# Two-layer graph convolution on eight cores: the first tile's scale folded into its weights, the adjacency loaded between the halves of the first tile

## The chip, the cores and the metric

The kernel runs on the 8 cores of one Trainium2 chip. Each core works on 4 of the 32 samples, with its own copy of the adjacency and the biases, and no core waits for another. The time is the device time of the slowest core in microseconds (us).

## What is computed

For every sample, x (256 rows by 1024 nodes) is layer-normalized along its 1024 columns and clipped at zero, giving h. A graph is made from the column means of h, and two graph convolutions with the weight matrix `adj` (256 by 256) and biases follow; their result is added to x.

```python
def _layernorm(x, axis=-1, eps=1e-05):
    m = jnp.mean(x, axis=axis, keepdims=True)
    v = jnp.var(x, axis=axis, keepdims=True)
    return (x - m) / jnp.sqrt(v + eps)

def _gc(x, adj, W, b):
    deg = adj.sum(axis=2, keepdims=True)
    deg = jnp.where(deg == 0, jnp.ones_like(deg), deg)
    h = x @ W.T + b
    return jnp.einsum('bij,bjh->bih', adj / deg, h)

h = jnp.maximum(_layernorm(x, axis=-1), 0.0)
adj_g = _construct_adj(h, 8)          # graph from the column means of h
g = jax.nn.relu(_gc(jnp.swapaxes(h, 1, 2), adj_g, adj, b1))
x = x + jnp.swapaxes(_gc(g, adj_g, adj, b2), 1, 2)
```

## The kernel before

A core's 4 samples are 8 tiles (n, k): sample n = 0 to 3, row half k = 0 or 1, each 128 rows by 1024 columns, handled in the order (0,0), (0,1), (1,0), ... (3,1). Each engine runs its own hand-written list of steps in program order; semaphores tie the lists together, so a step that waits holds up everything behind it on its engine.

**Loads.** All go through the queue of SP (lines 341 to 352): the first tile in two column halves of 256 KB (L349, each with its own semaphore), then the adjacency, 256 KB (L350), then the seven other tiles, 512 KB each (L344).

**Normalization.** For each tile VectorE (DVE) takes statistics of both halves (`bn_part`, L809) and joins them (`bn_end`, L814); ScalarE (ACT) takes the square root (`std_dev`, L575); DVE inverts it (L822), refines it in three small steps (`newton_a`, `newton_b`, `newton_c`: L831, L836, L841) and makes the shift (L846); ACT then writes h = relu(x * rstd + shift) over the whole tile and its row sums (`h_tile`, L584). For tiles (1,0) and (1,1) the small steps run on GpSimd (POOL).

**Raw weights.** TensorE (PE) transposes `adj` into one PSUM bank (`weights_raw`, L1153) and DVE copies it to `w_raw` (`weights_raw_back`, L769). The products of sample 0 use `w_raw` (`gemm1_k0` and `gemm1_k1`, L1210). Before them PE runs 5 fill-in matmuls (`warm`, L1284). A scaled weight matrix, made later (L551, L1164, L557), serves the other samples. PE also sums the columns of h with a one-hot matrix (`colsum`, L1174), from which the hubs of the graph are ranked.

**Order on DVE at the start**, which matters most here:

```python
for hf in range(NH):
    bn_part(0, 0, hf)
bn_end(0, 0)
norm(0, 0)             # L822, L831, L836, L841, L846
weights_raw_back()     # L769
row_max()              # L774, reads adj
bn_part(0, 1, 0)       # first statistics of the second tile
```

After that come the statistics and small steps of the tiles (0,1) to (3,1) in a row, then the ranking, and late in the kernel the outputs (`output`, L965) with the flag of a fallback path, which is read by each engine at its end.

Of the kernel before, what the change touches and what calls it, by code (L numbers as in the profile page):

```python
# [7 lines left out]
def adjacency_gnn_kernel(nc, x, adj, b1, b2, out):  # L8
# [17 lines left out]
    ALU = mybir.AluOpType  # L26
# [3 lines left out]
    B, S, N = x.shape  # L30
# [25 lines left out]
    with ctx:  # L56
        def sb(name, shape, dt=F32):
            return ctx.enter_context(nc.sbuf_tensor(name, shape, dt))
# [23 lines left out]
        w_t = sb("w_t", [P, 2, KT, S], F16)  # L82
        ident = sb("ident", [P, P])
        onehot = sb("onehot", [P, 2 * 32])
        ramp = sb("ramp", [P, QUAD])
        ramp_t = sb("ramp_t", [P, QUAD])
        ones = sb("ones", [1, P])
# [76 lines left out]
        w_transposed = sem("w_transposed")  # L164
        w_ready = sem("w_ready")
        w_raw_transposed = sem("w_raw_transposed")
        w_raw_ready = sem("w_raw_ready")
        x_in = [[[sem(f"x_in{n}_{k}_{hf}") for hf in range(NH if (n, k) == TILES[0] else 1)] for k in range(KT)]
                for n in range(B)]
        s_fvset = sem("ranking_buffers_set")  # L170
# [27 lines left out]
        s_gemm1 = sem("gemm1_done")  # L198
        s_aside = sem_per_tile("product1_set_aside")
        s_g = sem_per_tile("g_ready")  # L200
        s_ghi = sem_per_tile("g_hi_ready")
        s_glo = sem_per_tile("g_lo_ready")
        s_gq = [sem(f"g_with_q_ready{k}") for k in range(KT)]
        s_u = [sem(f"hub_value_ready{n}") for n in range(B)]
        s_uchain = sem("dve_hub_value_chain")
# [112 lines left out]
        HUBS_OF_ACT = 4  # L318
        PRODUCT1_RAW = (0,)

        def product1_scale(n, m):
            return sc1_raw[:, 0:1] if n in PRODUCT1_RAW else sc1[:, m, 0:1]

# [17 lines left out]
        @block.sync  # L341
        def _(sp):
            def load(n, k):
                sp.dma_start(x_sb[:, n, k, :], x[n, k * P:(k + 1) * P, :]).then_inc(x_in[n][k][0], 16)  # L344

            n, k = TILES[0]
            for hf in range(NH):
                cols = slice(hf * HALF, (hf + 1) * HALF)
                sp.dma_start(x_sb[:, n, k, cols], x[n, k * P:(k + 1) * P, cols]).then_inc(x_in[n][k][hf], 16)  # L349
            sp.dma_start(adj_sb[:, :, :], adj.rearrange("(m p) s -> p m s", p=P)).then_inc(in_adj, 16)  # L350
            for tile in TILES[1:]:
                load(*tile)

            stores = 0
            for n in range(B):
                for m in range(KT):
                    parts = pieces(n, m)
                    stored = parts if n == B - 1 else [slice(0, N)]
                    for z, cols in enumerate(stored):

                        stores += 1
                        if (n, m) == LAST and z == len(stored) - 1:
                            continue
                        sp.wait_ge(s_o[n][m], z + 1 if len(stored) > 1 else len(parts))
                        sp.dma_start(out[n, m * P:(m + 1) * P, cols], result[:, n, m, cols]).then_inc(s_stored, 16)
            flag = read_flag(sp, "any_sp")

            def any_sp(n):

                sp.wait_ge(s_stored, 16 * stores)  # L370
                for k in range(KT):
# [12 lines left out]
        def _(pool):  # L384
            pool.memset(ident[:, :], 0.0).then_inc(s_cleared, 1)
            pool.memset(onehot[:, :], 0.0).then_inc(s_cleared, 1)
            pool.memset(eps_t[:, :], EPS * HS ** -2).then_inc(consts, 1)
            pool.memset(ones[:, :], 1.0).then_inc(consts, 1)
            pool.memset(rows_used[:, :], 0.0).then_inc(s_cleared, 1)
            pool.memset(flags[:, :], 0.0).then_inc(s_cleared, 1)  # L390
            pool.wait_ge(s_cleared, 4)
            pool.memset(onehot[:, 32:33], 1.0).then_inc(consts, 1)
            pool.memset(best1[:, :], FILLER).then_inc(s_fvset, 1)
            pool.memset(fv[:, N:N + 8], FILLER).then_inc(s_fvset, 1)
# [4 lines left out]
            def link(ins):  # L399

                steps[0] += 1
                ins.then_inc(s_pchain, 1)
                pool.wait_ge(s_pchain, steps[0])

            def norm(n, k):

# [93 lines left out]
            def add_bias2(n, m):  # L500
# [3 lines left out]
                pool.tensor_scalar(x_sb[:, n, m], x_sb[:, n, m], 1.0, b2_t[:, m:m + 1], ALU.mult, ALU.add  # L504
                                   ).then_inc(s_xb[n][m], 1)

            bound()
            add_bias2(0, 0)
            for tile in NORM_ON_POOL:
# [29 lines left out]
        def _(act):  # L539
# [32 lines left out]
            def std_dev(n, k):  # L572
# [2 lines left out]
                nc.scalar.activation(std[:, n, k:k + 1], meanvar[:, n, k, 1:2], ACT.Sqrt, bias=eps_t[:, 0:1],  # L575
                                     scale=HS ** -2).then_inc(s_std, 1)

            def h_tile(n, k):

                if (n, k) in NORM_ON_POOL:  # L580
                    act.wait_ge(s_norm_pool, NORM_ON_POOL.index((n, k)) + 1)
                else:
                    act.wait_ge(s_norm, NORM_ON_DVE.index((n, k)) + 1)
                nc.scalar.activation(h_f32[:, n, k], x_sb[:, n, k], ACT.Relu,  # L584
                                     bias=nmr[:, n, k:k + 1], scale=rstd[:, n, k:k + 1],
                                     accum_out=h_sum[:, k, n:n + 1]).then_inc(s_h[n][k], 1)
# [57 lines left out]
                                     bias=q8[:, n, m:m + 1]).then_inc(s_ghi[n][m], 1)  # L644

            std_dev(0, 0)
            h_tile(0, 0)
            std_dev(0, 1)
            weights_scaled()
            h_tile(0, 1)  # L650
# [62 lines left out]
        def _(dve):  # L713
# [28 lines left out]
            def identity():  # L742

                ci.link(V.memset(ramp[:, 0:1], 0.0))
                for w in (1, 2, 4, 8, 16):
                    ci.link(V.tensor_scalar(ramp[:, w:2 * w], ramp[:, 0:w], float(w), None, ALU.add))
                ci.link(V.transpose(ramp_t[:, :], ramp[:, :]))
                dve.wait_ge(s_cleared, 4)
# [17 lines left out]
            def weights_raw_back():  # L766

                dve.wait_ge(w_raw_transposed, 1)
                V.tensor_copy(w_raw[:, :, :].rearrange("p k s -> p (k s)"), ps_ring[2][:, 1]).then_inc(w_raw_ready, 1)  # L769

            def row_max():

# [61 lines left out]
            def newton_b(n, k):  # L834
                cn.reach()
                cn.mark(V.tensor_scalar(nrm[:, n, 2, k:k + 1], nrm[:, n, 1, k:k + 1], nrm[:, n, 0, k:k + 1],  # L836
                                        -0.5 * HS ** -2, ALU.mult, ALU.mult))

            def newton_c(n, k):
                cn.reach()  # L840
# [129 lines left out]
            for hf in range(NH):  # L970
                bn_part(0, 0, hf)
            bn_end(0, 0)
            norm(0, 0)
            weights_raw_back()
            row_max()
            bn_part(0, 1, 0)
            row_floor()
# [59 lines left out]
            flag_out()  # L1037
            output(2, 1)
            output(3, 0)
            output(3, 1)  # L1040
            dve.wait_ge(s_chain, c.n)

# [97 lines left out]
            when_flagged(dve, any_dve)  # L1140

        @block.tensor
        def _(pe):
# [3 lines left out]
            def weights_raw():  # L1147

                pe.wait_ge(in_adj, 16)
                for k in range(KT):  # L1150
                    for m in range(KT):
                        at = (k * KT + m) * P
                        ins = nc.tensor.transpose(ps_ring[2][:, 1, at:at + P], adj_sb[:, m, k * P:(k + 1) * P],  # L1153
                                                  ident[:, :])
                ins.then_inc(w_raw_transposed, 1)

            def weights():

                pe.wait_ge(s_wscaled, KT)
                pe.wait_ge(w_raw_ready, 1)  # L1160
                for k in range(KT):
                    for m in range(KT):
                        at = (k * KT + m) * P
                        ins = nc.tensor.transpose(ps_ring[2][:, 1, at:at + P], w_scaled[:, m, k * P:(k + 1) * P],  # L1164
                                                  ident[:, :])
                ins.then_inc(w_transposed, 1)

            def colsum(n, first=0, end=KT):

                for k in range(first, end):  # L1170
                    pe.wait_ge(s_h[n][k], 1)
                    for q in range(NQ):

                        ins = MM(ps_cs[QUAD * q:QUAD * (q + 1), 0:QW], onehot[:, QUAD - n:2 * QUAD - n],  # L1174
                                 h_f32[:, n, k, q * QW:(q + 1) * QW],
                                 start=(n == 0 and k == 0), stop=(n == B - 1 and k == KT - 1))
                if end == KT:
                    ins.then_inc(s_cs, 1)
# [14 lines left out]
            def gemm1(n, m, k):  # L1193
# [1 line left out]
                if k == 0:  # L1195
                    unit_free("gemm1", n, m)
                if n in PRODUCT1_RAW:
                    pe.wait_ge(w_raw_ready, 1)
# [158 lines left out]
```

## Time and profile before

| | us |
|---|---|
| median of 3 runs | 70.87 (70.86 to 70.98) |
| the profiled execution's own time | 70.64 |
| its span, slowest core (core 0) | 68.8 |
| spans of the other cores | 67.4 to 68.6 |
| PE busy on core 0 | 61.8 (90% of the span) |
| DVE busy on core 0 | 54.3 (79%) |
| ACT busy on core 0 | 46.0 (67%) |
| POOL busy on core 0 | 35.4 (51%) |

The span runs from the first to the last instruction of the slowest core; 1.84 us of the execution's time lie around it. Busy shares are averages over the whole span, and the start (before 14 us) looks different from the rest.

### The profile page before, as it was taken

The numbers are of one execution on the slowest core, as the hardware profiler recorded it, in microseconds if no ns is written. First come the engines' busy times: TensorE is split into PE (matmuls) and PEld (weight loads), VectorE is DVE, ScalarE is ACT, GpSimd is POOL, SyncE is SP. The second block draws the span as 40 slices with busy tenths as digits, with TensorE's granted clock in tenths as the row PEclk, the third lists the DMA queues.
The fourth block names the chain that finished last, engine by engine and source line by source line (L and its number), as shares of the span: only waits on it lengthen the run. The fifth ranks groups of instructions, "written<-read, shape, count | busy, mean of one in ns | idle before, by whom it ended". The sixth has DMA issues, their size and how long they took to land.

```text
span 68.8 us, 1207 instructions; the slowest of 8 cores (67.4 to 68.8 us)
## 1 busy us (share of the span) xinstructions
PE 61.8 (90%) x306; PEld 31.7 (46%) x306; DVE 54.3 (79%) x155; ACT 46.0 (67%) x91; POOL 35.4 (51%) x107
## 2 busy tenths in 40 slices
PE   1999899989999999899999999999999999999300
PEld 1999684434354233364444444443444444446100
DVE  4776279899997989368988997799999999956500
ACT  0701700793999869999399699999999999500000
POOL 5000000736799899999998049189836836000000
PEclk9999999999999999999999999999999999999999
DMA  0789799999300000000000000000520941999650
GB/s 0 274 168 155 189 322 324 329 341 350 138 7 10 0 0 0 0 0 0 0 10 0 0 0 0 0 0 0 238 76 36 403 172 41 393 391 304 241 163 26
DMA packets 3170, 8.77 MB, mean 128 GB/s; under 512 B 340, under 2 KB 856, under 8 KB 3160
## 3 DMA queue, kind: packets, MB, share of 16 engines
q1 hardware_dynamic: 3008, 8.52, 37.9%
q10 hardware_dynamic: 152, 0.13, 0.6%
q8 instruction: 4, 0.07, 0.4%
q14 instruction: 6, 0.05, 0.3%
HBM read 4.46 MB, written 4.19 MB: 126 GB/s over the span
## 4 chain that ended last, share of the span: by engine, by line
PE 53%; DVE 15%; DMA 12%; ACT 8%; SPq 2%; issue 2%; POOL 2%; DVEq 0%; POOLq 0%
PE ps_ring L1240 30%; PE ps_ring L1210 18%; DMA x_sb<-x 12%; DVE stats L809 9%; ACT h_f L584 6%; PE ps_cs L1240 2%; ACT g_f L602 1%; DVE meanvar L814 1%; SPq L349 1%; PE ps_mv L1264 1%; DVE nmr L846 1%; DVE nrm L831 1%; PE ps_cs L1174 1%; DVE nrm L822 1%; ACT std L575 1%
## 5 line engine op out<-in xcount | busy, mean ns | idle before, releaser
L1240 PE MATMUL ps_ring<-g_split,w_t 128*128 128x512 f16 (+1 forms) x78 | 15.9, 363 | 0.0
L965 DVE SCALAR_TENSOR_TENSOR h_f<-ps_ring,sc,x_sb 128x512 f32<-128x512 f32 (+1 forms) x16 | 10.7, 708 | 1.5 <-PE ps_ring L1240 1.2
L584 ACT ACTIVATE h_f<-x_sb,nmr,rstd 128x1024 f32<-128x1024 f32 x8 | 9.9, 1238 | 2.4 <-DVE nmr L846 1.8
L1240 PEld LDWEIGHTS ps_ring<-g_split,w_t 128*128 128x128 f16 x78 | 7.5, 98 | 8.3 <-issue 0.6
L809 DVE BATCH_NORM_STATS2 stats<-x_sb 128x6 f32<-128x512 f32 x16 | 10.7, 678 | 0.7 <-DMA x_sb<-x 0.7
L1210 PE MATMUL ps_ring<-h_split,w_t 128*128 128x512 f16 x48 | 10.5, 379 | 0.0
L457 POOL TENSOR_TENSOR h_split<-h_f,h_split 128x1024 f16<-128x1024 f32 x4 | 8.4, 2126 | 0.2
L954 DVE SCALAR_TENSOR_TENSOR g_split<-g_f,q,g_split 128x1024 f16<-128x1024 f32 x6 | 7.5, 1280 | 0.5 <-POOL g_split L497 0.5
L617 ACT ACTIVATE g_f<-g_f,bq,sc 128x1024 f32<-128x1024 f32 x6 | 7.4, 1232 | 0.7 <-DVE bq L898 0.7
L1210 PE MATMUL ps_ring<-h_f,w_t 128*128 128x512 f32 x16 | 7.7, 612 | 0.0
L1210 PE MATMUL ps_ring<-h_f,w_raw 128*128 128x512 f32 x16 | 7.3, 597 | 0.2 <-ACT h_f L584 0.2
L575 ACT ACTIVATE std<-meanvar,eps_t 128x1 f32<-128x1 f32 x8 | 2.3, 292 | 7.4 <-DVE meanvar L814 7.3
L1210 PEld LDWEIGHTS ps_ring<-h_split,w_t 128*128 128x128 f16 x48 | 4.7, 99 | 5.4
L430 POOL TENSOR_SCALAR setup<-setup 128x1 f32<-128x1 f32 x2 | 0.5, 266 | 10.7 <-DVE setup L791 10.7
L1284 PE MATMUL ps_ring<-ident 128*128 128x128 f32 x30 | 5.6, 363 | 0.1
L643 ACT ACTIVATE g_split<-g_f,q 128x1024 f16<-128x1024 f32 x5 | 5.5, 1139 | 0.1
L1284 PEld LDWEIGHTS ps_ring<-ident 128*128 128x128 f32 x30 | 5.2, 271 | 0.3 <-DVE rows_used L754 0.3
L336 POOL COPY hub_p<-g_f 128x2 f32 x24 | 4.2, 230 | 2.2 <-ACT g_f L602 1.7
L1240 PE MATMUL ps_ring<-g_f,w_t 128*128 128x512 f32 x12 | 5.3, 592 | 0.0
L490 POOL COPY g_split<-u_split 128x4 f16 x24 | 3.2, 201 | 3.0 <-DVE g_split L954 2.8
L907 DVE COPY g_f<-ps_ring 128x1024 f32<-128x1024 f32 x4 | 4.8, 1210 | 0.0
L1174 PE MATMUL ps_cs<-h_f,onehot 128*32 128x256 f32 x64 | 4.5, 386 | 0.3 <-ACT h_f L584 0.3
(123 smaller groups left out, 92.7 us busy)
## 6 DMA issues: line engine op xcount, KB each, us to landing
x_sb<-x SPq DMA_DIRECT2D x7, 512.0 KB, 11.4
out<-h_f SPq DMA_DIRECT2D x6, 512.0 KB, 3.3
out<-h_f SPq DMA_DIRECT2D x3, 256.0 KB, 3.0
x_sb<-x SPq DMA_DIRECT2D x2, 256.0 KB, 3.1
adj_sb<-adj SPq DMA_DIRECT2D x1, 256.0 KB, 6.4
out<-h_f SPq DMA_DIRECT2D x1, 128.0 KB, 3.3
out<-h_f ACTq DMA_DIRECT2D x1, 128.0 KB, 3.6
bias_rows<-b ACTq DMA_DIRECT2D x2, 1.0 KB
```

Of the source, the lines that this page charges most:

```text
L457: pool.tensor_tensor(h_split[:, n, 1, k], h_f32[:, n, k], h_split[:, n, 0, k], ALU.subtract).then_inc(s_hlo[n][k], 1)
L584: nc.scalar.activation(h_f32[:, n, k], x_sb[:, n, k], ACT.Relu, bias=nmr[:, n, k:k + 1], scale=rstd[:, n, k:k + 1], accum_out=h_sum[:, k, ...
L617: nc.scalar.activation(g_f32[:, n, m], g_f32[:, n, m], ACT.Relu, bias=bq[:, n, m:m + 1], scale=product1_scale(n, m), accum_out=g_sum[:, n, ...
L643: nc.scalar.activation(g_split[:, n, 0, m], g_f32[:, n, m], ACT.Identity, bias=q8[:, n, m:m + 1]).then_inc(s_ghi[n][m], 1)
L809: c.mark(V.bn_stats(stats[:, n, k, hf], x_sb[:, n, k, hf * HALF:(hf + 1) * HALF]))
L907: V.tensor_copy(g_f32[:, n, m], unit("gemm1", n, m)[:, :, :].rearrange("p a n -> p (a n)")).then_inc(s_aside[n][m], 1)
L954: V.scalar_tensor_tensor(g_split[:, n, 1, m], g_f32[:, n, m], q8[:, n, m:m + 1], g_split[:, n, 0, m], ALU.add, ALU.subtract).then_inc(s_gl ...
L965: V.scalar_tensor_tensor(result[:, n, m, cols], place(n, m, cols), sc2[:, m:m + 1], x_sb[:, n, m, cols], ALU.mult, ALU.add).then_inc(s_o[n ...
L1174: ins = MM(ps_cs[QUAD * q:QUAD * (q + 1), 0:QW], onehot[:, QUAD - n:2 * QUAD - n], h_f32[:, n, k, q * QW:(q + 1) * QW], start=(n == 0 and ...
L1210: ins = MM(unit("gemm1", n, m)[:, hf], w[:, m * P:(m + 1) * P], src[:, hf * HALF:(hf + 1) * HALF], start=k == 0 and z == 0, stop=k == KT - ...
L1240: ins = MM(place(n, m, cols), w[:, m * P:(m + 1) * P], src[:, cols], start=z == 0, stop=z == len(terms) - 1)
L1284: MM(ps_ring[2][:, 0, 0:P], ident[:, :], ident[:, :], start=True, stop=True)
```

## The change

Two edits are made at the start, and one small one at the end. (1) The adjacency is issued second, between the two halves of the first tile. (2) The first tile is no longer scaled: ACT writes relu(x - mean), which needs the mean alone; the scale rstd is multiplied into `w_raw[:, 0]` when DVE copies it from PSUM, into the column of a second one-hot matrix (`scalehot`) for the column sums, and by POOL into the row sums. The copy of the raw weights is split: k = 0 on DVE (scaled), k = 1 on ACT, from two PSUM banks; `gemm1` waits for each part by itself. (3) DVE reads the fallback flag ahead of its last output instead of behind it. `weights`, the scaled weights' transposes on PE, wait for both parts.

```diff
+            load_half(0)
             sp.dma_start(adj_sb[:, :, :], adj.rearrange("(m p) s -> p m s", p=P)).then_inc(in_adj, 16)
+            load_half(1)
             for tile in TILES[1:]:
                 load(*tile)
...
+            pool.memset(scalehot[:, :], 0.0).then_inc(s_cleared, 1)
...
-            pool.wait_ge(s_cleared, 4)
+            pool.wait_ge(s_cleared, 5)
...
+            def centred_total():
+                n, k = CENTRED
+                pool.wait_ge(s_norm, 1)
+                pool.wait_ge(s_h[n][k], 1)
+                link(pool.tensor_scalar(h_sum[:, k, n:n + 1], centred_sum[:, :], first_scale, None, ALU.mult))
...
+            centred_total()
             bound()
...
+            def h_centred(n, k):
+                act.wait_ge(s_centre, 1)
+                nc.scalar.activation(h_f32[:, n, k], x_sb[:, n, k], ACT.Relu, bias=minus_mean[:, 0:1], scale=1.0,
+                                     accum_out=centred_sum[:, 0:1]).then_inc(s_h[n][k], 1)
+
+            def weights_raw_back(k):
+                act.wait_ge(w_raw_transposed, k + 1)
+                nc.scalar.activation(w_raw[:, k], raw_bank(k)[:, k * S:(k + 1) * S], ACT.Copy
+                                     ).then_inc(w_raw_ready[k], 1)
...
             std_dev(0, 0)
-            h_tile(0, 0)
+            h_centred(0, 0)
+            weights_raw_back(1)
             std_dev(0, 1)
...
-                dve.wait_ge(w_raw_transposed, 1)
-                V.tensor_copy(w_raw[:, :, :].rearrange("p k s -> p (k s)"), ps_ring[2][:, 1]).then_inc(w_raw_ready, 1)
+                dve.wait_ge(w_raw_transposed, k + 1)
+                dve.wait_ge(s_norm, 1)
+                V.tensor_scalar(w_raw[:, k], raw_bank(k)[:, k * S:(k + 1) * S], first_scale, None, ALU.mult
+                                ).then_inc(w_raw_ready[k], 1)
...
+            def centre(n, k):
+                dve.wait_ge(s_var, TURN[n, k] + 1)
+                V.tensor_scalar(minus_mean[:, 0:1], meanvar[:, n, k, 0:1], -1.0, None, ALU.mult).then_inc(s_centre, 1)
...
             bn_end(0, 0)
-            norm(0, 0)
-            weights_raw_back()
+            centre(0, 0)
+            inverse_std(0, 0)
+            newton_a(0, 0)
+            newton_b(0, 0)
+            newton_c_centred(0, 0)
+            weights_raw_back(0)
             row_max()
...
             output(3, 0)
+            flag = read_flag(dve, "any_dve")
             output(3, 1)
...
-                        ins = MM(ps_cs[QUAD * q:QUAD * (q + 1), 0:QW], onehot[:, QUAD - n:2 * QUAD - n],
+                        hot = scalehot if (n, k) == CENTRED else onehot
+                        ins = MM(ps_cs[QUAD * q:QUAD * (q + 1), 0:QW], hot[:, QUAD - n:2 * QUAD - n],
...
-                    pe.wait_ge(w_raw_ready, 1)
+                    pe.wait_ge(w_raw_ready[k], 1)
+                    if k == 0 and UNIT_OF["gemm1", n, m] in RAW_UNITS:
+                        pe.wait_ge(w_raw_ready[RAW_UNITS.index(UNIT_OF["gemm1", n, m])], 1)
```

`newton_c_centred` is `newton_c` with its result written to `first_scale`, the nonzero column of `scalehot`; the shift (L846) of the first tile is gone. `raw_bank(k)` is a bank of ring buffer 2 for k = 0 and of ring buffer 1 for k = 1.

## Rows read from the trace of the kernel before

**Rows 1.** Cores: span and mean granted TensorE clock of each
```profile
core 0: 68.8 us, clock 0.999
...
core 5: 68.6 us, clock 0.985
core 6: 67.4 us, clock 0.994
```

**Rows 2.** Chain that ended last, core 0: start us, us, what
```profile
2.17 8.12 DMA x_sb<-x
...
10.32 0.69 DVE stats L809
...
31.16 10.38 PE ps_ring L1210 x48
```

**Rows 3.** Chain that ended last, core 5
```profile
1.65 5.89 DMA adj_sb<-adj
...
30.32 10.38 PE ps_ring L1210 x48
```

**Rows 4.** Timeline of DVE, core 5, 5.4 to 9.6 us
```profile
5.61 0.69 DVE L809 BATCH_NORM_STATS2 stats<-x_sb 128x6 f32<-128x512 f32 x1 [1.28 <-DMA x_sb<-x]
...
6.97 0.16 DVE L822 RECIPROCAL nrm<-std 128x1 f32<-128x1 f32 x1 [0.43 <-ACT std L575]
...
7.99 0.21 DVE L846 TENSOR_SCALAR nmr<-meanvar,rstd 128x1 f32<-128x1 f32 x1
8.28 0.69 DVE L769 COPY w_raw<-ps_ring 128x512 f32<-128x512 f32 x1
8.89 0.67 DVE L774 TENSOR_REDUCE setup<-adj_sb 128x2 f32<-128x512 f32 x1
9.48 0.68 DVE L809 BATCH_NORM_STATS2 stats<-x_sb 128x6 f32<-128x512 f32 x1
```

**Rows 5.** Loads of core 5, issue to landing: line L349, then line L344
```profile
DMA to landing us min/median/max: 2.9/3.6/4.4
...
DMA to landing us min/median/max: 7.2/9.9/12.0
```

**Rows 6.** Timeline of DVE, core 0: the second half's statistics
```profile
4.70 0.69 DVE L809 BATCH_NORM_STATS2 stats<-x_sb 128x6 f32<-128x512 f32 x1 [0.47 <-DMA x_sb<-x]
```

**Rows 7.** Timeline of SP, core 0: issue of the adjacency load
```profile
1.66 0.47 SPq L350 DMA_DIRECT2D adj_sb<-adj  x1
```

**Rows 8.** Line L350, core 0: issue to landing of that load
```profile
DMA to landing us min/median/max: 6.4/6.4/6.4
```

**Rows 9.** Line L350, core 6, issued at 1.66 us there too
```profile
DMA to landing us min/median/max: 4.3/4.3/4.3
```

**Rows 10.** Timeline of DVE, core 6, 4.5 to 9.0 us
```profile
4.95 0.69 DVE L809 BATCH_NORM_STATS2 stats<-x_sb 128x6 f32<-128x512 f32 x1 [0.34 <-DMA x_sb<-x]
...
8.65 0.69 DVE L809 BATCH_NORM_STATS2 stats<-x_sb 128x6 f32<-128x512 f32 x1
```

**Rows 11.** Windows, core 0: PE, PEld, DVE, ACT, POOL busy, PEclk, DMA, GB/s
```profile
6.00:7.00 1.00, 1.00 (x7) 1.00 (x6) 0.76 (x4) 0.03 (x1) 0.00 (x0) 1.00 1.13 127
...
11.00:12.00 1.00, 1.00 (x4) 0.49 (x3) 1.00 (x9) 0.05 (x1) 0.00 (x0) 1.00 0.97 348
```

**Rows 12.** Timeline of ACT, core 0
```profile
7.33 1.24 ACT L584 ACTIVATE h_f<-x_sb,nmr,rstd 128x1024 f32<-128x1024 f32 x1 [1.30 <-DVE nmr L846]
...
15.18 0.58 ACT L557 ACTIVATE w_t<-ps_ring 128x512 f32<-128x512 f32 x1
...
33.62 0.60 ACT L672 ACTIVATE hub_p<-g_f 128x2 f32 x5 [0.97 <-issue]
```

**Rows 13.** Timeline of PE, core 0: the first products
```profile
10.06 3.60 PE L1210 MATMUL ps_ring<-h_f,w_raw 128*128 128x512 f32 x8
```

**Rows 14.** Waits before 14 us, core 0: who for whom, us, times, longest
```profile
POOL setup L430 <- DVE setup L791: 10.7, 1, 10.7
```

**Rows 15.** Timeline of DVE, core 0: the last three outputs
```profile
62.98 1.72 DVE L965 SCALAR_TENSOR_TENSOR h_f<-ps_ring,sc,x_sb 128x512 f32<-128x512 f32 x3 [0.61 <-PE ps_ring L1240]
```

More of the change, by code:

```diff
@@ L84, in adjacency_gnn_kernel @@
         onehot = sb("onehot", [P, 2 * 32])
+        scalehot = sb("scalehot", [P, 2 * 32])
+        minus_mean = sb("minus_mean", [P, 1])
+        centred_sum = sb("centred_sum", [P, 1])
         ramp = sb("ramp", [P, QUAD])
@@ L166, in adjacency_gnn_kernel @@
         w_raw_transposed = sem("w_raw_transposed")
-        w_raw_ready = sem("w_raw_ready")
+        w_raw_ready = [sem(f"w_raw_ready{k}") for k in range(KT)]
+        s_centre = sem("minus_mean_ready")
         x_in = [[[sem(f"x_in{n}_{k}_{hf}") for hf in range(NH if (n, k) == TILES[0] else 1)] for k in range(KT)]
@@ L200, in adjacency_gnn_kernel @@
         s_g = sem_per_tile("g_ready")
-        s_ghi = sem_per_tile("g_hi_ready")
-        s_glo = sem_per_tile("g_lo_ready")
+        s_ghi = sem_per_tile("g_hi_ready", 1)
+        s_glo = sem_per_tile("g_lo_ready", 1)
         s_gq = [sem(f"g_with_q_ready{k}") for k in range(KT)]
@@ L319, in adjacency_gnn_kernel, with raw_bank @@
         PRODUCT1_RAW = (0,)
+        CENTRED = TILES[0]
+        RAW_UNITS = (2, UNIT_OF["gemm1", 0, 1])
+        def raw_bank(k):
+            return ps_ring[RAW_UNITS[k]][:, 1]
+        first_scale = scalehot[:, QUAD:QUAD + 1]
         def product1_scale(n, m):
@@ L344, in load, with load_half @@
                 sp.dma_start(x_sb[:, n, k, :], x[n, k * P:(k + 1) * P, :]).then_inc(x_in[n][k][0], 16)
-            n, k = TILES[0]
-            for hf in range(NH):
+            def load_half(hf):
+                n, k = TILES[0]
                 cols = slice(hf * HALF, (hf + 1) * HALF)
                 sp.dma_start(x_sb[:, n, k, cols], x[n, k * P:(k + 1) * P, cols]).then_inc(x_in[n][k][hf], 16)
+            load_half(0)
             sp.dma_start(adj_sb[:, :, :], adj.rearrange("(m p) s -> p m s", p=P)).then_inc(in_adj, 16)
+            load_half(1)
             for tile in TILES[1:]:
@@ L747, in identity @@
                 ci.link(V.transpose(ramp_t[:, :], ramp[:, :]))
-                dve.wait_ge(s_cleared, 4)
+                dve.wait_ge(s_cleared, 5)
                 for q in range(NQ):
@@ L764, in bias_copy, with weights_raw_back @@
                                 apply_absolute_value=True).then_inc(s_b1abs, 1)
-            def weights_raw_back():
-                dve.wait_ge(w_raw_transposed, 1)
-                V.tensor_copy(w_raw[:, :, :].rearrange("p k s -> p (k s)"), ps_ring[2][:, 1]).then_inc(w_raw_ready, 1)
+            def weights_raw_back(k):
+                dve.wait_ge(w_raw_transposed, k + 1)
+                dve.wait_ge(s_norm, 1)
+                V.tensor_scalar(w_raw[:, k], raw_bank(k)[:, k * S:(k + 1) * S], first_scale, None, ALU.mult
+                                ).then_inc(w_raw_ready[k], 1)
             def row_max():
@@ L837, in newton_b, with newton_c_centred @@
                                         -0.5 * HS ** -2, ALU.mult, ALU.mult))
+            def centre(n, k):
+                dve.wait_ge(s_var, TURN[n, k] + 1)
+                V.tensor_scalar(minus_mean[:, 0:1], meanvar[:, n, k, 0:1], -1.0, None, ALU.mult).then_inc(s_centre, 1)
+            def newton_c_centred(n, k):
+                cn.reach()
+                dve.wait_ge(s_cleared, 5)
+                ins = V.tensor_scalar(first_scale, nrm[:, n, 2, k:k + 1], 1.5, nrm[:, n, 0, k:k + 1], ALU.add, ALU.mult)
+                ins.then_inc(s_norm, 1)
             def newton_c(n, k):
@@ L1138, in any_dve @@
                 dve.wait_ge(s_chain, c.n)
-            when_flagged(dve, any_dve)
+            when_flagged(dve, any_dve, flag)
         @block.tensor
@@ L1152, in weights_raw @@
                         at = (k * KT + m) * P
-                        ins = nc.tensor.transpose(ps_ring[2][:, 1, at:at + P], adj_sb[:, m, k * P:(k + 1) * P],
+                        ins = nc.tensor.transpose(raw_bank(k)[:, at:at + P], adj_sb[:, m, k * P:(k + 1) * P],
                                                   ident[:, :])
-                ins.then_inc(w_raw_transposed, 1)
+                    ins.then_inc(w_raw_transposed, 1)
             def weights():
                 pe.wait_ge(s_wscaled, KT)
-                pe.wait_ge(w_raw_ready, 1)
+                for ready in w_raw_ready:
+                    pe.wait_ge(ready, 1)
                 for k in range(KT):
@@ L1197, in gemm1 @@
                 if n in PRODUCT1_RAW:
-                    pe.wait_ge(w_raw_ready, 1)
+                    pe.wait_ge(w_raw_ready[k], 1)
+                    if k == 0 and UNIT_OF["gemm1", n, m] in RAW_UNITS:
+                        pe.wait_ge(w_raw_ready[RAW_UNITS.index(UNIT_OF["gemm1", n, m])], 1)
                     products = [(w_raw[:, k], h_f32[:, n, k], s_h[n][k])]
```

## The prediction

> **What bounds the kernel now.** I read the spans of the cores first [rows 1]: the time is that of the slowest core, core 0 with 68.8 us, and the cores are spread from 67.4 us (core 6) up. The profiled execution took 70.64 us, so 1.84 us lie around the span; its median over the runs is 70.87, 0.23 more. I sum against 70.64.
>
> Next the chain of waits of core 0 [rows 2]. It begins with a load that is waited for until 10.29, goes on with DVE's first statistics of tile (0,1) at 10.32, and reaches the long row of PE's matmuls at 31.16; from there PE sets the pace to the end. The reader is to see two distances: 31.16 - 10.32 = 20.84 us from DVE's start on tile (0,1) to PE's long row, and 68.8 - 31.16 = 37.64 us from there to the end of the span. Core 5 starts the same statistics at 9.48 [rows 4] and PE's long row at 30.32 [rows 3]: again 20.84. So everything from DVE's start on tile (0,1) is rigid, and the question is when that start comes. Core 5 then needs 68.6 - 30.32 = 38.28 us.
>
> Then the timeline of DVE ahead of that start. On core 5 [rows 4] DVE begins the second half's statistics of tile (0,0) at 5.61, is through its small steps at about 8.2, copies `w_raw` at 8.28 (the adjacency landed at 1.65 + 5.89 = 7.54 [rows 3], and PE's transposes come between), finds the row maxima at 8.89, and starts tile (0,1) at 9.48. Tile (0,1) itself had landed at about 2.12 + 7.2 = 9.3 [rows 5]. So core 5 is bound by the adjacency through DVE; core 0 is bound by the landing of tile (0,1), a little behind the same point.
>
> Last the landings. On core 5 the halves of the first tile land at most 4.4 us after issue (the second at 5.59), the adjacency at 7.54, tile (0,1) at 9.3 [rows 3, 5]. On core 0: adjacency at 1.66 + 6.4 = 8.06 [rows 7, 8]. On the quickest core, 6, the adjacency lands at 1.66 + 4.3 = 5.96 [rows 9]. The windows show why the spread is so wide: on core 0 the loads move 127 GB/s between 6 and 7 us with the DMA engines fully busy, and 348 GB/s between 11 and 12 [rows 11].
>
> **The change part by part.** *The order of the loads.* Three transfers of 256 KB stay ahead of tile (0,1); the second half becomes the third of them. The trace does not show this order. As one bound I take that the third place keeps its time: the half lands when the adjacency lands now, at 7.54 on core 5 and 8.06 on core 0. As the other I take the narrowest gap between second and third landing that I have: on core 6 the statistics of the second half start at 4.95 and the adjacency lands at 5.96, so 1.0 us. I take the first, since the size is the same and the DMA engines are busy without a gap in that stretch [rows 11], so what is third waits for the same work ahead of it.
>
> The Trainium skill (DMA: Bandwidth & Descriptors, Queues, rings and completion order) says that each DMA engine takes the descriptors of a queue in ring order, and that a transfer counts as done once every engine it uses has landed its part. By that rule the third transfer's landing hardly depends on which of the three it is, and the sum stays as it is below; if instead each transfer kept its own time from issue, the result would be the first case of the rivals. The landings of core 5 in issue order agree with it, but no run here shows the new order yet.
>
> *The fold on DVE.* From the start of the second half's statistics, core 5 [rows 4]: the last small step before the shift ends and the shift starts at 7.99 - 5.61 = 2.38 us. `centre` is one more instruction of the shift's kind, 0.21, and lies in the 0.43 us in which DVE waits for ACT's square root: no cost. The shift goes, so the copy of `w_raw[:, 0]` starts at +2.38. It handles half the elements of the copy at L769, which holds DVE for 8.89 - 8.28 = 0.61: about 0.31 (between 0.2, a small step's time, and 0.61). Then the row maxima, 9.48 - 8.89 = 0.59. DVE is ready for tile (0,1) 2.38 + 0.31 + 0.59 = 3.28 us after it starts on the second half (3.17 to 3.58).
>
> *The new start on tile (0,1).* Core 5: the half lands at 7.54, DVE starts 0.03 later, as it did after 5.59 to within rounding; 7.57 + 3.28 = 10.85, against 9.48 now: 1.37 later. Tile (0,1), at 9.3, no longer matters. Core 0: 8.06 + 0.03 + 3.28 = 11.37 against 10.32: 1.05 later. What was needed before at that point was the adjacency plus about 2 us (7.54 to 9.48); now it is the last half plus 3.28, because statistics and small steps, which used to run while the adjacency was still on its way, come behind the last landing.
>
> *The fold on ACT and PE.* ACT can start h(0,0) as soon as mean and square root are done, instead of at 7.33 - 4.70 = 2.63 us behind the statistics' start on core 0 [rows 6, 12]. `std_dev` ends about 1.35 behind it (0.03 ahead of the reciprocal, 6.97 - 5.61 = 1.36), so 1.3 us earlier. The first products then start about 2.75 us behind the second half, at 10.3 on core 5 and 10.85 on core 0, where they start at 10.06 now [rows 13]: 0.8 later there, less than DVE's delay. This saving therefore lies off the path that sets the end. PE idles before these products; its granted clock in the windows is 1.00, and I put no loss on it. ACT's copy of `w_raw[:, 1]` is half of a 0.58 us copy of PSUM, 0.29 [rows 12]; it is needed by the second pair of products, half of 3.60 = 1.8 us later [rows 13]. Nothing, or 0.3 us if that cover were gone.
>
> *POOL.* The added memset runs before 2 us, and `centred_total` waits for h(0,0) ahead of `bound`, which waits 10.7 us for DVE anyway [rows 14]. Nothing; without the cover one small instruction, under 0.3 us.
>
> *The flag.* DVE loads one register ahead of the last output. Nearest row: ACT's 0.97 us before the hub copies, in which eight are loaded [rows 12]. DVE idles 0.61 us there for PE [rows 15]. So between nothing and 0.97 - 0.61 = 0.36 us; one register being the smaller load, I take nothing. At its old place the load ran while the last store was landing, so nothing is won.
>
> *Sum.* Core 5: 10.85 + 20.84 + 38.28 = 69.97. Core 0: 11.37 + 20.84 + 37.64 = 69.85. The slowest span grows from 68.8 to 69.97, by 1.17: 70.64 + 1.17 = 71.81 us, 1.7% slower.
>
> **The rivals.** *The third place costs little.* If the half keeps its own time and just moves with its issue (0.47 us later, rows 7), core 5 is ready at 5.61 + 0.47 + 3.28 = 9.36 and core 0 at 8.45; tile (0,1) then binds at 9.3 and 10.32, and nothing changes: 70.64. With core 6's gap of 1.0 us, core 5 starts at 6.61 + 3.28 = 9.89, span 69.01, time 70.85. For it: the gap on core 6. Against: DVE's waits on the adjacency on the cores that set the time.
>
> *Faster: the stall belongs to the adjacency in third place.* If reading it between the halves takes the slow stretch away [rows 11] and all cores load like core 6, DVE starts at 5.96 + 0.03 + 3.28 = 9.27 and the span is 67.4 + (9.27 - 8.65) = 68.02 [rows 1, 9, 10], time 69.86. It decides from the point where core 0's third landing comes below 10.32 - 3.31 = 7.01, 1.05 us earlier than now, with tile (0,1) earlier too. Against: the same bytes go through the same engines.
>
> In the Trainium skill (HBM Reference, Specifications) a core has about 358 GB/s when its pair streams too; the 127 GB/s between 6 and 7 us are far below it, and the 348 later agree. At that rate the first 768 KB would take about 2.2 us, an estimate, and the faster rival would win more than its own sum gives; no row shows the start at this rate.
>
> *Slower still.* The third landing later than any now, or the flag's 0.36 us and the copy's 0.30 on top: 71.81 + 0.66 = 72.47.
>
> **How the numbers follow.** A change of 0.2% (0.14 us) is about what a measurement of this kernel can tell from none. Chances: forecast 0.58; slower still 0.11; third place costs little 0.15, of which 0.11 stay within 0.2% and 0.04 (core 6's gap) go over; faster 0.16. So slower 0.73, same 0.11, faster 0.16. The likeliest time is 71.8, and by itself it spans 71.2 to 72.3, as the third landing moves by half a microsecond. The range reaches down to the case without change, 70.6, and up to 72.4.
>
> **What would show it.** Right: in the chain of the slowest core the load waited for is the second half of the first tile, landing near 7.5 to 8; the first products wait for h or `w_raw`, not for the fill-in matmuls; DVE starts tile (0,1) about 3.3 us behind the second half's statistics, at 10.8 to 11.4, and PE's long row comes 20.84 later. ACT's first h starts about 1.3 us earlier behind the second half than now. Wrong: a second half that lands before 7 us on every core, or a distance other than 20.84.

## The result, and the profile after

The changed kernel takes 71.51 us in the median of five runs (71.24 to 71.61), beside 70.86 (70.34 to 70.98) for the kernel before. The ratio is 1.0102, with an interval from 1.0077 to 1.0127: slower, by some 0.65 us. The profiled execution took 71.24 us; its span is 69.4 us, so the same 1.84 us lie around it as before. In some executions the cores of one die are a few per cent slower; the ratios leave these executions out, the medians and ranges keep them.

The slowest core is now core 4, and core 5 of the same kernel is one of the quicker ones (span and granted clock of each):

```profile
core 4: 69.4 us, clock 1.000
core 5: 68.3 us, clock 0.988
```

Spans run from 67.7 to 69.4 us, and the mean clock is near full on all cores. The chain that ended last, core 4 (start us, us, what):

```profile
1.64 6.40 DMA x_sb<-x
8.07 0.71 DVE stats L848
...
10.52 0.48 DVE w_raw L807
11.01 0.59 DVE setup L813
11.60 0.60 DVE stats L848
...
32.35 10.38 PE ps_ring L1269 x48
```

The load at its head is now the second half of the first tile, issued third at 1.64 and landed at 8.04; in [rows 3] the adjacency stood there. L848 is the statistics line (L809 before) and L1269 the first products' line (L1210). DVE's timeline on core 4, the stretch that answers to [rows 4]:

```profile
5.98 0.69 DVE L848 BATCH_NORM_STATS2 stats<-x_sb 128x6 f32<-128x512 f32 x1 [2.57 <-DMA x_sb<-x]
8.07 0.69 DVE L848 BATCH_NORM_STATS2 stats<-x_sb 128x6 f32<-128x512 f32 x1 [1.39 <-DMA x_sb<-x]
8.80 0.21 DVE L853 BATCH_NORM_AGGREGATE meanvar<-stats 128x2 f32<-128x12 f32 x1
9.04 0.15 DVE L881 TENSOR_SCALAR minus_mean<-meanvar 128x1 f32<-128x1 f32 x1
9.43 0.16 DVE L861 RECIPROCAL nrm<-std 128x1 f32<-128x1 f32 x1 [0.24 <-ACT std L599]
...
10.20 0.21 DVE L886 TENSOR_SCALAR scalehot<-nrm 128x1 f32<-128x1 f32 x1
10.52 0.48 DVE L807 TENSOR_SCALAR w_raw<-ps_ring,scalehot 128x256 f32<-128x256 f32 x1
10.92 0.68 DVE L813 TENSOR_REDUCE setup<-adj_sb 128x2 f32<-128x512 f32 x1
11.51 0.68 DVE L848 BATCH_NORM_STATS2 stats<-x_sb 128x6 f32<-128x512 f32 x1
```

The reader is to see that from 8.07 on nothing on DVE waits for a load: statistics, small steps, copy and maxima stand behind the last landing, and tile (0,1) starts at 11.51, 3.44 us after the second half. `minus_mean` lies in the wait for ACT's square root. From 11.51 to PE's long row at 32.35 it is 20.84 us, as in [rows 2], and in [rows 3, 4]. PE's timeline on core 4 around the first products, the wait ahead of them in brackets:

```profile
8.19 1.38 PE L1343 MATMUL ps_ring<-ident 128*128 128x128 f32 x10
11.06 3.70 PE L1269 MATMUL ps_ring<-h_f,w_raw 128*128 128x512 f32 x8 [1.49 <-DVE w_raw L807]
```

PE idles 1.49 us behind its fill-in matmuls and then still runs the first products in 3.70 us, against 3.60 in [rows 13]. ACT, core 4, beside [rows 6, 12]:

```profile
9.31 1.13 ACT L605 ACTIVATE h_f<-x_sb,minus_mean 128x1024 f32<-128x1024 f32 x1
...
10.44 0.36 ACT L611 ACTIVATE w_raw<-ps_ring 128x256 f32<-128x256 f32 x1
```

h(0,0) starts 9.31 - 8.07 = 1.24 us behind the second half's statistics, where it took 2.63: 1.39 sooner.

Last the end of the kernel. The last three outputs on DVE, core 5 before and core 4 after:

```profile
62.17 1.73 DVE L965 SCALAR_TENSOR_TENSOR h_f<-ps_ring,sc,x_sb 128x512 f32<-128x512 f32 x3 [0.61 <-PE ps_ring L1240]
64.17 1.73 DVE L1015 SCALAR_TENSOR_TENSOR h_f<-ps_ring,sc,x_sb 128x512 f32<-128x512 f32 x3 [0.61 <-PE ps_ring L1299]
```

The last store is ACT's; its time from issue to landing stands at the end of a line, again core 5 before and core 4 after:

```profile
out<-h_f ACTq DMA_DIRECT2D x1, 128.0 KB, 4.1
out<-h_f ACTq DMA_DIRECT2D x1, 128.0 KB, 3.0
```

Each engine closes with a DRAIN at L56, SP's behind the landing of the last store; the span ends 0.2 to 0.3 us behind the last of them. Before, core 4 (ns, then start us):

```profile
L56 SPq DRAIN  x1: 7/7/7, 68.1 to 68.1; - x1
L56 DVEq DRAIN  x1: 57/57/57, 68.2 to 68.2; - x1
```

And after, core 4:

```profile
L56 DVEq DRAIN  x1: 59/59/59, 68.6 to 68.6; - x1
...
L56 SPq DRAIN  x1: 7/7/7, 69.1 to 69.1; - x1
```

Before, DVE's closing came last on cores 4, 5 and 7 (on core 7 at 68.1, SP's at 67.3) and up to 0.4 us ahead of SP's on the others; on the slowest, core 0, SP's was last by 0.1. After, SP's comes last on all eight. The flag's load on DVE moved from behind the last outputs to ahead of them; its branch, core 4 after, comes at 65.4:

```profile
L260 DVEq COMPARE_BRANCH  x1: 72/72/72, 65.4 to 65.4; - x1
```

The last three outputs start at 64.17, so the branch comes 1.2 us behind their start; on core 5 before it was 64.4 - 62.17 = 2.2 us. DVE's DRAIN follows the branch by 3.2 us here.

### The profile page after: what moved, and what is told of

The parts are those of the page before. It is cut to its first block, busy times and chain, and to the rows that moved or that the text cites. A ratio compares the mean times of both kernels' runs of the same rounds, so it can differ in the third digit from the quotient of the medians.

```text
span 69.4 us, 1212 instructions; the slowest of 8 cores (67.7 to 69.4 us)
## 1 busy us (share of the span) xinstructions
PE 60.9 (88%) x306; PEld 30.8 (44%) x306; DVE 53.8 (78%) x155; ACT 46.0 (66%) x92; POOL 35.7 (51%) x109
## 4 chain that ended last, share of the span: by engine, by line
PE 52%; DVE 19%; DMA 9%; ACT 8%; issue 2%; POOL 2%; SPq 1%; DVEq 0%; POOLq 0%; ACTq 0%
PE ps_ring L1299 30%; PE ps_ring L1269 18%; DVE stats L848 10%; DMA x_sb<-x 9%; ACT h_f L620 6%; PE ps_cs L1299 2%; DVE meanvar L853 2%; ACT g_f L638 1%; DVE nrm L870 1%; ACT std L599 1%; PE ps_mv L1323 1%; DVE nrm L861 1%; DVE nrm L875 1%; DVE nmr L896 1%; PE ps_cs L1231 1%
## 5 line engine op out<-in xcount | busy, mean ns | idle before, releaser
L848 DVE BATCH_NORM_STATS2 stats<-x_sb 128x6 f32<-128x512 f32 x16 | 10.7, 677 | 4.0 <-DMA x_sb<-x 4.0
L1269 PE MATMUL ps_ring<-h_split,w_t 128*128 128x512 f16 x48 | 10.5, 379 | 0.0
L620 ACT ACTIVATE h_f<-x_sb,nmr,rstd 128x1024 f32<-128x1024 f32 x7 | 8.7, 1238 | 1.1 <-DVE nmr L896 0.5
L1269 PE MATMUL ps_ring<-h_f,w_raw 128*128 128x512 f32 x16 | 7.4, 603 | 1.8 <-DVE w_raw L807 1.5
L1269 PE MATMUL ps_ring<-h_f,w_t 128*128 128x512 f32 x16 | 7.7, 612 | 0.0
L1269 PEld LDWEIGHTS ps_ring<-h_split,w_t 128*128 128x128 f16 x48 | 4.7, 99 | 5.5
L1269 PEld LDWEIGHTS ps_ring<-h_f,w_raw 128*128 128x128 f32 x16 | 2.9, 190 | 5.3 <-issue 3.7
L1343 PE MATMUL ps_ring<-ident 128*128 128x128 f32 x30 | 4.6, 314 | 0.0
L527 POOL TENSOR_SCALAR x_sb<-x_sb,bias_t 128x1024 f32<-128x1024 f32 x4 | 4.5, 1118 | 0.1
```

Source lines behind the costliest of these rows:

```text
L848: c.mark(V.bn_stats(stats[:, n, k, hf], x_sb[:, n, k, hf * HALF:(hf + 1) * HALF]))
L1269: ins = MM(unit("gemm1", n, m)[:, hf], w[:, m * P:(m + 1) * P], src[:, hf * HALF:(hf + 1) * HALF], start=k == 0 and z == 0, stop=k == KT - ...
L1343: MM(ps_ring[2][:, 0, 0:P], ident[:, :], ident[:, :], start=True, stop=True)
```

## The experiments

Ratios are to the kernel before, run beside the kernel in question on one chip. It took 70.65 us beside the order alone, the flag's two kernels and the first run of the adjacency third; 71.18 beside the longer fill-in, the adjacency first, the half of another tile and the first run of both copies on ACT; 71.23 beside the last four. The expectations are times, and where the kernel before took 71.18 the ratio is the fairer measure.

**The order alone.** The kernel before, with nothing of the change but the adjacency between the halves.

```diff
-            for hf in range(NH):
-                ...
-            sp.dma_start(adj_sb[:, :, :], ...)
+            load_half(0)
+            sp.dma_start(adj_sb[:, :, :], ...)
+            load_half(1)
```

> The kernel before with the adjacency between the halves and nothing else: no fold, no flag edit. Theory A (the third landing stays where it is and statistics, small steps, copy and maxima come behind it, 3.7 to 3.9 us): DVE starts tile (0,1) at 11.4 to 12.0 on the slowest cores, 72.0 to 72.5. Rival B (each load keeps its own time, the delay came with the fold): 70.7 to 71.0.

Measured: 73.67 us (73.29 to 74.67), ratio 1.0398 (1.0352 to 1.0444). This is 2.8 (by the ratio) to 3.0 us slower, more than either figure. DVE needs 3.70 us from the second half to tile (0,1) on core 2 (7.87 to 11.57), which is only 0.26 more than with the fold. The rest stands on PE, core 2:

```profile
7.97 1.38 PE L1287 MATMUL ps_ring<-ident 128*128 128x128 f32 x10
11.98 4.51 PE L1213 MATMUL ps_ring<-h_f,w_raw 128*128 128x512 f32 x6 [2.62 <-ACT h_f L587]
```

and in the window from 12 us of the same core (PE, PEld, DVE, ACT, POOL busy, granted clock, DMA share, GB/s):

```profile
12.00:14.00 2.00, 2.00 (x3) 0.96 (x4) 1.76 (x11) 0.80 (x3) 0.48 (x2) 0.50 1.04 332
```

PE had idled 2.62 us for h(0,0); the granted clock then stood at 0.50, the 1.2 GHz level, and from DVE's start on tile (0,1) to PE's long row it took 22.4 to 22.6 us on cores 2, 4, 5 and 6, where the other four have 20.92 to 20.94. Without the fold the new order costs the clock too.

**The same with more fill-in matmuls.** To see how much of it is the clock:

```diff
-        PE_ORDER = (..., ("weights_raw",), ("bias",), ("warm", 5),
+        PE_ORDER = (..., ("weights_raw",), ("bias",), ("warm", 14),
```

> The kernel before with the adjacency between the halves, and 14 fill-in matmuls instead of 5 ahead of the first products (2.5 us more of them). With 5 it took 73.67, PE idled 2.6 us before the first products on a slow core, and its granted clock was 0.50 behind that. Theory A (the clock is what that kernel lost beyond DVE's delay): clock 1.00 at 12 to 14 us on all cores, first products 3.7 us instead of 5.4, time 71.9 to 72.4. Rival B (the loss has another cause): 73.2 or more.

Measured: 72.89 us (72.51 to 72.99), ratio 1.0236 (1.0196 to 1.0276). The time lies between the two figures; the ratio times 70.65 gives 72.3, within theory A's. The fill-in now ends late enough that PE idles 0.62 us on core 5, and the clock holds there:

```profile
12.00:14.00 2.00, 1.87 (x5) 0.94 (x6) 1.76 (x11) 0.66 (x3) 0.34 (x2) 1.00 0.95 322
```

The first products take 3.60 to 3.67 us again on all cores. Of the order's 4.0% in the kernel without the fold, 1.6% (some 1.15 us, by the two intervals known to about 0.4) went with the clock; the distances in the trace above, 22.4 to 22.6 against 20.9 us, say 1.5 to 1.7. The longer fill-in itself holds up the products on four cores (21.2 to 22.4 us to the long row), but not on the slowest, core 1 (20.93).

**The adjacency third, all else changed.** This puts the order back and keeps fold and flag; it ran twice.

```diff
             load_half(0)
-            sp.dma_start(adj_sb[:, :, :], ...)
             load_half(1)
+            sp.dma_start(adj_sb[:, :, :], ...)
```

> The changed kernel with the adjacency back in third place; fold and flag stay. Theory A (the order alone costs time; the fold saves DVE about 0.5 us between the landing of the adjacency and tile (0,1)): at or under the kernel before, 70.2 to 70.7; DVE starts tile (0,1) about 1.45 us behind the adjacency's landing where it took about 1.95, or at the landing of tile (0,1) itself. Rival B (the fold costs time by itself, through the longer copy of w_raw and the waits on its scale): 70.9 to 71.5.

Measured: 70.02 us (69.76 to 70.40), ratio 0.9898 (0.9860 to 0.9936). It beats both kernels. DVE on its slowest core, 6:

```profile
6.68 0.21 DVE L886 TENSOR_SCALAR scalehot<-nrm 128x1 f32<-128x1 f32 x1
8.40 0.48 DVE L807 TENSOR_SCALAR w_raw<-ps_ring,scalehot 128x256 f32<-128x256 f32 x1 [1.51 <-PE ps_ring L1208]
8.80 0.68 DVE L813 TENSOR_REDUCE setup<-adj_sb 128x2 f32<-128x512 f32 x1
10.29 0.70 DVE L848 BATCH_NORM_STATS2 stats<-x_sb 128x6 f32<-128x512 f32 x1 [0.81 <-DMA x_sb<-x]
```

The small steps are through at 6.9 us, 1.5 us before the weights can be copied: they ran while the adjacency was on its way. DVE is ready for tile (0,1) at 9.48 and then waits 0.81 us for that tile's own landing, which is now the bound on this core.

**The adjacency first.** The changed kernel with the adjacency ahead of both halves.

```diff
-            load_half(0)
             sp.dma_start(adj_sb[:, :, :], ...)
+            load_half(0)
             load_half(1)
```

> The changed kernel with the adjacency issued ahead of both halves. Theory A (three loads of 256 KB share one stream, and what lands third lands at 5.7 to 8.2 us after the start whichever it is): the second half is third again, DVE starts tile (0,1) at 9.3 to 11.6 on the cores, time 71.2 to 71.8, as the changed kernel. Rival B (every place that the adjacency is moved ahead costs again, because its load holds up the halves behind it): 72.2 or more. Rival C (it is the place between the halves that hurts): 70.0 to 70.7.

Measured: 72.29 us (72.11 to 72.59), ratio 1.0154 (1.0103 to 1.0206). The time is in rival B's range, but its reason is not there: the half in third place lands at 7.29 us on average over the eight cores, where other orders have 7.1 to 7.7, so again not at a time of its own. The ratio is 0.5% above the changed kernel's, and the intervals overlap. The fill-in matmuls, behind the adjacency, are now through early, and on core 3 PE idles 2.19 us:

```profile
7.43 1.38 PE L1343 MATMUL ps_ring<-ident 128*128 128x128 f32 x10
11.01 5.40 PE L1269 MATMUL ps_ring<-h_f,w_raw 128*128 128x512 f32 x8 [2.19 <-DVE w_raw L807]
```

The products take 5.40 us instead of 3.70, and the windows of that core show the clock fall:

```profile
9.00:11.00 2.00, 0.00 (x0) 0.00 (x0) 1.48 (x7) 1.69 (x4) 0.30 (x1) 1.00 1.12 320
11.00:13.00 2.00, 1.99 (x4) 1.01 (x5) 2.00 (x8) 0.00 (x0) 0.00 (x0) 0.83 0.99 299
13.00:15.00 2.00, 2.00 (x3) 0.67 (x2) 1.66 (x11) 1.46 (x4) 1.35 (x4) 0.50 0.94 324
```

Core 3 is the slowest with 70.7 us, and takes 21.79 us to the long row instead of 20.84; on core 6 the products take 5.40 us too, after 2.06 us of idle time.

**Half of another tile second.** Cores 0 and 1, 2 and 3, 4 and 5, 6 and 7 are called pairs here. Is it the adjacency as such that delays the first half on one core of a pair (core 4 after: 5.2 us from issue, core 5: 2.9)? Here half of tile (0,1) goes second, then the second half of the first tile, then the adjacency.

```diff
             load_half(0)
+            load_half(0, TILES[1])
+            load_half(1)
             sp.dma_start(adj_sb[:, :, :], ...)
-            load_half(1)
-            for tile in TILES[1:]:
+            load_half(1, TILES[1])
+            for tile in TILES[2:]:
```

> The changed kernel with half of tile (0,1) in second place and the adjacency fourth: half, half of (0,1), half, adjacency, half of (0,1). It asks what holds the first half up, which landed 4.9 us or more after its issue on one core of each pair (0,1), (2,3), (4,5), (6,7) with the adjacency second, and 4.5 at most with it third. Theory A (the adjacency itself does it, with its rows of 1 KB): the first half lands 2.6 to 4.5 us after issue on every core, and the third load by about 7 us. Rival B (any load in second place does it, by the stream of the pair): the first half is again 4.9 us or more on one core of each pair. The time is over the changed kernel either way, 71.8 to 73, since DVE waits for the adjacency in fourth place.

Measured: 73.72 us (72.61 to 74.01), ratio 1.0276 (1.0195 to 1.0356), from two executions. The halves' line has four loads. The shortest of the four landings is that of the first half; core 5:

```profile
DMA to landing us min/median/max: 4.7/6.6/8.1
```

On core 4 the shortest is 2.7. Cores 0, 2, 5 and 7 have 5.8, 4.7, 4.7 and 6.0, their partners at most 2.9. So it isn't the adjacency: another tile's half in second place does the same. The half in third place landed later here than in any other order, at 7.97 us on average; why is open.

**The flag, undone and alone.** First the changed kernel with the register loaded behind the last output again, then the kernel before with that move as its only edit (the lines the other way round).

```diff
-            flag = read_flag(dve, "any_dve")
             output(3, 1)
...
-            when_flagged(dve, any_dve, flag)
+            when_flagged(dve, any_dve)
```

> The changed kernel with the flag read behind the last output again; the order of the loads and the fold stay. Theory A (the flag edit is worth a part of a microsecond, since DVE's end-of-kernel step came about 3.2 to 4.3 us behind its branch and was the last to end on cores 4, 5 and 7 before): some 0.3 to 0.6 us over the changed kernel, 71.8 to 72.1, with DVE's closing step again as late as SP's or later on most cores. Rival B (the shorter tail is the last store landing faster by chance, 3.0 instead of 3.6 us): 71.5, as the changed kernel, within 0.2%.

> The kernel before with the flag read ahead of the last output and nothing else. Theory A (the closing step of DVE is on the path of the end on most cores): 70.3 to 70.6, 0.3 to 0.6 less than before. Rival B (the tail is the store's landing): 70.8 to 70.9. If the register load delayed the last output: up to 71.2.

Measured: undone 71.81 us (71.72 to 72.29), ratio 1.0165 (1.0123 to 1.0208), so 0.4 to 0.5 us above the changed kernel (1.0102, and 1.0090 in a repetition below, neither run beside it); alone 70.42 (69.86 to 71.58), ratio 0.9954 (0.9923 to 0.9985), 0.2 to 0.3 us faster. Undone, the DRAINs of its slowest core, 2, stand so:

```profile
L56 SPq DRAIN  x1: 7/7/7, 69.3 to 69.3; - x1
...
L56 DVEq DRAIN  x1: 57/57/57, 69.9 to 69.9; - x1
```

DVE's is last, by 0.6 us. With the load at its old place DVE's DRAIN was last on seven cores undone, by 0.33 us as a mean over all eight (none counted where SP's was last), and on three before, by 0.13; with the load moved, on none of the 72 cores of nine profiles. From the start of the last three outputs to the later of the two DRAINs it is, as a mean over eight cores, 5.57 us undone and 5.17 in the changed kernel, 5.79 before and 5.56 with the flag alone. That goes the way of the gains, but can't size them: two profiles of the version with the adjacency third have 5.29 and 5.76.

**Fold, flag and order on one chip.** Three versions and a repetition: the fold alone (adjacency third, flag at its old place), fold and flag (the adjacency third, again), and the changed kernel again.

```diff
 fold alone, against the changed kernel:
             load_half(0)
-            sp.dma_start(adj_sb[:, :, :], ...)
             load_half(1)
+            sp.dma_start(adj_sb[:, :, :], ...)
...
-            flag = read_flag(dve, "any_dve")
...
-            when_flagged(dve, any_dve, flag)
+            when_flagged(dve, any_dve)
```

> The kernel before with the fold alone: adjacency third, flag behind the last output. Theory A (fold and flag gain each by itself; the flag alone gave 0.23 us): 0.2 to 0.45 us under the kernel before, and 0.2 to 0.45 over the one with the flag edit. Rival B (the fold gains nothing with the adjacency third, since tile (0,1)'s landing binds the slowest cores): within 0.14 us of the kernel before.

> The kernel with the adjacency third, fold and flag edit, a second time, beside the next three on one chip. It took 0.9898 of the kernel before (0.986 to 0.9936). Theory (order costs, fold and flag gain): 0.986 to 0.994 again. Rival (that chip was lucky): 0.997 or more.

> The changed kernel itself, a second time, on the same chip as its parts. Theory: 1.008 to 1.013 of the kernel before, and 1.2 to 1.6 us over the same kernel with the adjacency third.

Measured, beside 71.23 for the kernel before:

| version | median us (range) | ratio (95%) |
|---|---|---|
| fold | 70.89 (70.53 to 72.91) | 0.9949 (0.9916 to 0.9982) |
| fold and flag | 70.56 (70.25 to 71.40) | 0.9903 (0.9869 to 0.9938) |
| fold, flag and order | 71.73 (71.44 to 72.67) | 1.0090 (1.0057 to 1.0123) |

By the ratios (times 71.23) the fold brings 0.36 us, the flag 0.33, and the order takes 1.33; the sum is 0.64 slower. Each ratio's interval reaches about 0.24 us to either side, so the order's cost is clear, while the flag's step from fold to fold and flag is not clear of nothing; in the profile of the fold alone DVE's DRAIN was last on three cores, by 0.04 us as a mean over eight. What the fold gains with the adjacency third can be seen in the time from the landing of tile (0,1) to DVE's start on it: as a mean over the cores 0.16 us before and 0.27 with the flag alone, and 0.05, 0.16 and 0.09 in the three profiles with the fold and one copy on DVE. That is less than 0.36; the rest is not accounted for.

**Both raw copies on ACT.** From the version with the adjacency third, DVE's copy of `w_raw[:, 0]` moved to ACT as well, with the scale as ACT's factor; it ran twice.

```diff
             h_centred(0, 0)
+            weights_raw_back(0)
             weights_raw_back(1)
...
-            weights_raw_back(0)      (DVE)
```

> The kernel with the adjacency third, fold and flag edit (70.02), with ACT making both copies of the raw weights, so that DVE is free 0.4 us sooner. Theory A (on the slowest cores DVE then waits for tile (0,1) to land, 9.8 to 10.3 us, with or without the copy): 69.8 to 70.1, no difference that can be told. Rival B (DVE's copy is on the path of the slowest cores): 69.6 or less.

> Both copies of the raw weights on ACT, adjacency third, fold and flag edit, on the same chip as the version with one copy on DVE. Theory A (tile (0,1)'s landing binds the slowest cores): within 0.3 us of that version either way. Rival B (DVE's copy binds): 0.4 us or more under it.

Measured: 70.80 us, ratio 0.9944 (0.9906 to 0.9983), and again 70.41, ratio 0.9877 (0.9841 to 0.9914), where the version with the copy on DVE, run beside it, had 70.56. Against that version's ratios (0.9898 and 0.9903) the first is higher and the second lower: not told apart. DVE on core 4 of the first run shows why little could come of it:

```profile
8.16 0.69 DVE L819 TENSOR_REDUCE setup<-adj_sb 128x2 f32<-128x512 f32 x1 [1.44 <-DMA adj_sb<-adj]
10.37 0.69 DVE L854 BATCH_NORM_STATS2 stats<-x_sb 128x6 f32<-128x512 f32 x1 [1.53 <-DMA x_sb<-x]
```

DVE, freed of the copy, is ready sooner, and waits for the landing of tile (0,1) instead.

## Why the prediction was right, and where it was off

*The third place keeps its time: right.* The third landing came at 7.06 us on average over eight cores before (5.94 to 8.06) and at 7.08 after (5.80 to 8.11). That the two means agree to 0.02 is luck: in the other profiles the mean is 7.05 to 7.65 with the adjacency third (six) and 7.12 to 7.29 with the second half behind the first half and the adjacency (five). So either load lands late in that place, the half no later than the adjacency; only with half of another tile second it was 7.97. On core 4 the adjacency landed at 7.4 us and the half behind it at 8.04, so the half did not keep the time that it had in second place (4.2 to 5.7 before), and the rival by which the third place costs little is out. The rival by which everything loads faster is out too: four cores still have their third landing at 7.67 to 8.11, past the 7.01 that it asked for. The Trainium skill (DMA: Bandwidth & Descriptors, Queues, rings and completion order) has each DMA engine take a queue's descriptors in ring order; the means of 7.1 to 7.7 us for either load in third place agree with it.

*DVE's work behind it: right, 0.16 too small.* Forecast 3.28 us, measured 3.44. The copy started 10.52 - 8.07 = 2.45 us behind the statistics, not 2.38, as it waits for the step that writes its scale, and it held DVE for 10.92 - 10.52 = 0.40, not 0.31; halving the elements did not halve the time. The maxima took 0.59 as put.

*Rigid from there to PE's long row: right, 20.84 again.* But it is rigid only while PE's clock holds and the later tiles are on time: with the adjacency first, core 2 took 21.9 us at full clock, with a wait of 0.98 us for a later load. "PE idles before these products; ... I put no loss on it" came true in the changed kernel, with 1.49 us of idle time and a clock of 1.00; before, on core 0, PE did not idle there at all, as its fill-in ran on to 10.22. The order by itself made PE idle 2.62 us and lost the clock. The fold, which I put off the path, is what covered this: h(0,0) starts 1.39 us sooner (1.3 forecast), and in three profiles of fold and order together PE idled 1.53 us at most.

*From the long row to the end: the step that failed.* On core 4 it took 69.4 - 32.35 = 37.05 us, where I kept core 5's 38.28. PE's part of it did not move: to the last three outputs it is 64.17 - 32.35 = 31.82, beside 62.17 - 30.32 = 31.85 on core 5 before. The 1.23 us came behind the last outputs. From their start to SP's DRAIN it was 6.03 us on core 5 before, with DVE's DRAIN 0.13 later, and 4.96 on core 4 after, with SP's last. So the larger part, 1.07 us, is the last store, which landed 4.1 us after its issue there and 3.0 here; the prediction kept that time fixed without a reason.

The flag is the smaller part. "At its old place the load ran while the last store was landing, so nothing is won" overlooked DVE's own closing, which came last on three of the eight cores, though not on the slowest. The move was worth 0.2 to 0.5 us in three comparisons, one of them not clear of nothing. "Slower still" had it as a cost; the load of 0.92 us on core 4 cost nothing, as it lay in DVE's wait for PE.

The faster store goes with the pairs. In the 14 profiles, the 15 cores that began their last outputs 1.5 us or more behind their partner have 4.92 us from there to SP's DRAIN as a mean, the 26 cores within 0.5 us of the partner 5.69. The new order sets the partners apart, 0.8 to 2.2 us after where it was 0.1 to 1.0 before, and a core that is late at the start wins some of it back at the end. That the partner's stores are out of the way by then would fit; no run took it apart.

*The sum, with the measured terms.* Core 4: 8.07 + 3.44 + 20.84 + 37.05 = 69.40, and 69.40 + 1.84 = 71.24. Against the forecast 69.97 for core 5, the landing is 0.50 later (8.07 for 7.57, but no later than core 0's), DVE's work 0.16 longer, the tail 1.23 shorter: 0.57 less in all. The start was sized well: the slowest core began tile (0,1) at 10.32 before and 11.51 after, 1.2 later, where 1.05 to 1.37 was forecast. With core 5's tail it would have come to 72.47, just past the range; that the store landed sooner is luck. By the edits instead of the stages, the order costs some 1.3 us, and fold and flag give back about half of it.

*Left open.* Why one core of each pair gets its first half late. With another load than the tile's own second half in second place, the first half landed 4.2 us or more after issue on one core of every pair and 3.2 or less on the other, in six profiles; in the seven profiles with the second half second, it was at most 4.4. That it costs time is not shown: before and after, the third landing comes at the same mean time, and at 8.06 and 8.11 on the latest core.

## What to carry to other kernels

The first loads of this kernel, of one size on one queue, landed in the order of their issue, and the third was late whichever of the three it was. Where that holds, ask what has to follow each load, and put last the one with the least work behind it, so that the others' work runs while it lands. Before a reordering, look at how long PE will idle at the new place, and whether another edit covers that. At the end of a kernel look at every engine's closing step, not at the last store alone; a small load of a register behind the last real work can be what the end waits for. And do not carry one core's tail over to another: it can change with what the neighbours do.

## What the runs showed of the hardware

- DVE's DRAIN came 3.2 to 4.3 us after the branch ahead of it, in the kernel before and after. What fills that time the trace doesn't show.
- PE's granted clock fell to 0.50, the 1.2 GHz level, behind 1.80 to 2.74 us of idle time on nine cores of three runs (order alone, adjacency first, half of another tile second); on six of them the eight first products came right behind it and took 5.16 to 5.40 us instead of 3.60 to 3.70. On other cores the clock held behind up to 2.67 us, so the length of the wait alone does not tell.
- The last store, 128 KB, landed 4.1 us after its issue on core 5 before and 3.0 on core 4 after.
- A copy from PSUM of 128 x 256 with a scale held DVE for 0.40 us; a plain one of 128 x 512 held it for 0.61 [rows 4].
